# Recommender tower on one core: the turned embeddings kept feature by feature

## The edit

`rows_t` is laid out as chunk, table, sample instead of chunk, sample, table. What writes it now writes runs of 128 adjacent samples; before, an eviction of a whole table wrote single elements 27 apart, and an eviction of a group wrote runs of four (or three). The matmul of one sample now reads its 26 weight columns and its 26 moving columns 128 elements (512 bytes) apart; before, they were adjacent. The number of instructions, the waits and the order of the steps stay as they are.

```diff
-        rows_t = sb("rows_t", [P, CHUNKS, P, NF])
+        rows_t = sb("rows_t", [P, CHUNKS, NF, P])
...
             c, first, end = GROUPS[n]
-            return copy(rows_t[:, c, :, first:end],
-                        turned_ps[turn_at["group", n] % 2][:, 0:end - first, :].rearrange("d f b -> d b f"))
+            return copy(rows_t[:, c, first:end, :], turned_ps[turn_at["group", n] % 2][:, 0:end - first, :])
...
                     for s in range(SQ):
-                        sample = rows_t[:, c, SQ * m + s, :]
+                        sample = rows_t[:, c, :, SQ * m + s]
                         last = nc.tensor.matmul(fill_bank(x)[QUAD * s:QUAD * s + NF - 1, k, 1:NF],
                                                 sample[:, 0:NF - 1], sample[:, 1:NF], start=True, stop=True)
...
-                    nc.scalar.copy(rows_t[:, 1:, :, k].rearrange("d c b -> d (c b)"),
-                                   turned_ps[turn_at["whole", k] % 2][:].rearrange("d a b -> d (a b)")[:, 0:B1]
-                                   ).then_inc(act_turned, 1)
+                    nc.scalar.copy(rows_t[:, 1:, k, :],
+                                   turned_ps[turn_at["whole", k] % 2][:, 0:CHUNKS - 1, :]).then_inc(act_turned, 1)
```

## What the kernel has to compute

```python
e = jnp.stack([tbl_0[ids[:, 0]], ..., tbl_26[ids[:, 26]]], axis=1)      # 512 x 27 x 128
dot = jnp.einsum('bnd,bmd->bnm', e, e)                                  # 512 x 27 x 27
z = dot.reshape(512, 27 * 27)[:, [i * 27 + j for j in range(1, 27) for i in range(j)]]
h = jnp.concatenate([z, dense_ctx], axis=1)                             # 512 x 367
h = jnp.maximum(h @ W_top1 + b_top1, 0.0)                               # 512 x 512
h = jnp.maximum(h @ W_top2 + b_top2, 0.0)                               # 512 x 256
y = h @ W_top3                                                          # 512 x 1
```

## Where the time went without the edit

| what | value |
|---|---|
| time, median of 3 runs (lowest to highest) | 152.67 us (152.18 to 153.21) |
| the profiled execution: span in the trace | 150.7 us |
| TensorE matmuls busy (share of the span) | 97.0 us (64%) |
| TensorE weight loads busy | 87.9 us (58%) |
| VectorE busy | 63.5 us (42%) |
| ScalarE busy | 67.1 us (45%) |
| GpSimd busy | 72.0 us (48%) |
| chain that ended last: SyncE's queue, DMA, TensorE, ScalarE | 30%, 28%, 25%, 6% |
| TensorE's matmuls of the dot products, 1024 records | 12.2 us |

### Profiler output for the unedited kernel

The page is one execution under the profiler, slowest core; times in us unless marked ns, Lnnn a source line. Parts: engine busy times, 40 slices in busy tenths (PEclk is TensorE's granted clock), DMA queues, the critical chain, the costliest instruction groups (busy, mean ns, idle before and its releaser), DMA issues.

```text
span 150.7 us, 3455 instructions
## 1 busy us (share of the span) xinstructions
PE 97.0 (64%) x1476; PEld 87.9 (58%) x1476; DVE 63.5 (42%) x95; ACT 67.1 (45%) x141; POOL 72.0 (48%) x79
## 2 busy tenths in 40 slices
PE   0007693208581956666078989788489968976993
PEld 0007681108471946565077879776379957966982
DVE  2337232754728145360456495901151325243321
ACT  3207315483919064640749578553160325422410
POOL 4777777787777777674710637777300000000000
PEclk9999978655998577869956999999955999999999
DMA  1544444444448974444433431211100000000000
GB/s 35 128 157 152 160 153 158 158 158 159 155 158 215 227 181 152 148 148 143 159 125 128 149 114 58 62 52 53 49 4 0 4 4 0 4 4 4 0 0 1
DMA packets 7472, 14.76 MB, mean 98 GB/s; under 512 B 2409, under 2 KB 4421, under 8 KB 7458
## 3 DMA queue, kind: packets, MB, share of 16 engines
q1 hardware_dynamic: 5154, 9.84, 19.7%
q0 software_dynamic: 2304, 4.72, 11.2%
HBM read 14.55 MB, written 0.00 MB: 97 GB/s over the span
## 4 chain that ended last, share of the span: by engine, by line
SPq 30%; DMA 28%; PE 25%; ACT 6%; issue 6%; DVE 3%; DVEq 0%; ACTq 0%
DMA table_sb<-in_tbl 28%; SPq L273 16%; SPq L271 13%; PE prod_ps L360 5%; PE turned_ps L331 4%; PE mlp_ps_dve L386 4%; PE mlp_ps_act L386 3%; PE mlp_ps_act L398 2%; PE turned_ps L386 2%; ACT rows_t L546 2%; PE mlp_ps_dve L398 2%; PE turned_ps L398 1%; DVE flipped_ps L448 1%; DVE table_lo L500 1%; ACT distance L569 1%
## 5 line engine op out<-in xcount | busy, mean ns | idle before, releaser
L304 POOL DMA_INDIRECT rows<-in_tbl,ids_sb x72 | 71.3, 990 | 34.3 <-issue 19.8
L331 PE MATMUL turned_ps<-onehot,table_hi 125*128 125x384 f32 x96 | 29.3, 439 | 38.3 <-ACT rows_t L546 24.8
L331 PEld LDWEIGHTS turned_ps<-onehot,table_hi 125*128 125x128 f32 x96 | 22.3, 253 | 41.3 <-ACT rows_t L546 27.1
L500 DVE TENSOR_TENSOR table_lo<-table_sb,table_hi 125x1024 fp32r<-125x1024 f32 x12 | 14.7, 1227 | 44.1 <-ACT table_hi L560 44.1
L508 DVE TENSOR_TENSOR onehot<-ids_wide,flipped_ps 125x1152 fp32r<-125x1152 int32 x24 | 31.4, 1347 | 4.3 <-DMA ids_wide<-in_ids_whole 4.3
L560 ACT CAST table_hi<-table_sb 125x1024 fp32r<-125x1024 f32 x12 | 12.6, 1046 | 39.7 <-DMA table_sb<-in_tbl 39.7
L331 PE MATMUL turned_ps<-onehot,table_lo 125*128 125x384 f32 x96 | 27.1, 416 | 0.1
L331 PEld LDWEIGHTS turned_ps<-onehot,table_lo 125*128 125x128 f32 x96 | 23.1, 250 | 0.3 <-DVE table_lo L500 0.3
L360 PE MATMUL prod_ps<-rows_t 128*26 128x26 f32 x1024 | 12.2, 191 | 7.0 <-issue 5.1
L360 PEld LDWEIGHTS prod_ps<-rows_t 128*26 128x26 f32 x1024 | 10.4, 103 | 9.3 <-issue 6.4
L344 PE MATMUL turned_ps<-ident,rows 128*128 128x128 f32 x72 | 12.7, 306 | 4.3 <-ACT rows_t L546 4.3
(11 more groups left out here) (44 smaller groups left out, 58.9 us busy)
## 6 DMA issues: line engine op xcount, KB each, us to landing
table_sb<-in_tbl SPq DMA_DIRECT2D x12, 500.0 KB
ids_wide<-in_ids_whole SPq DMA_DIRECT2D x12, 187.5 KB
rows<-in_tbl,ids_sb POOLq DMA_INDIRECT x72, 3.9
w_sb<-in_w SPq DMA_DIRECT2D x1, 768.0 KB, 12.8
w_sb<-in_w SPq DMA_DIRECT2D x1, 512.0 KB, 12.1
ids_sb<-in_ids SPq DMA_DIRECT2D x1, 36.0 KB, 1.8
packed<-in_dense SPq DMA_DIRECT2D x1, 32.0 KB, 8.0
w_sb<-in_w SPq DMA_DIRECT2D x1, 1.0 KB, 10.4
```

The costliest lines, as they stand in the source:

```text
L304: nc.gpsimd.indirect_dma_start(out=rows[:, c % ROWBUFS, slot, :], out_offset=None, in_=tables[slot][:, :], in_offset=bass.IndirectOffsetOn ...
L331: last = nc.tensor.matmul(ps[:].rearrange("d a b -> d (a b)")[:, 0:B1], part[:, k % PARTBUFS, b * P:(b + 1) * P], onehot[:, k % PARTBUFS, ...
L500: nc.vector.tensor_tensor(table_lo[:, k % PARTBUFS, :], table_sb[:, k % TABLEBUFS, :], table_hi[:, k % PARTBUFS, :].bitcast(F32), ALU.subt ...
```

## Measured

Slower: a run takes 7.6% more time than it did.

| | before | after |
|---|---|---|
| time, median of 4 runs each (lowest to highest) | 152.43 us (152.13 to 153.21) | 163.81 us (162.49 to 165.13) |
| ratio after to before, 95% interval | | 1.0762 (1.0681 to 1.0843) |
| span of the profiled execution | 150.7 us | 161.8 us |
| products of samples, TensorE matmuls busy | 12.2 us | 30.9 us |
| idle time of TensorE's matmuls before these products, put down to "issue" | 5.1 us | none listed |

The change makes the kernel 7.6% slower. The ratio compares the faster executions only, and the profiled one of after, at 165.13 us, is not among them: it lies 1.6% above the fastest.

The account below looks back on a forecast made before the run. Waits for tables and their buffers bound the kernel up to 91 us, then ScalarE's evictions and TensorE's products. About plus 3.8 us for three chunks' products, less 1.1 us for evictions, gave 155.3 us, range 151.0 to 162.0.

Parts of the forecast that it names:

- a gain of 1.1: Three ScalarE evictions of whole tables on the chain, written contiguously, save 0.37 us each, 1.1 us on the three.
- the price of a strided record: TensorE's products of samples: records double to about 25 ns with columns 512 bytes apart, a chunk taking 6.3 us.
- The upper end: Products of a chunk: about 9 us where the stall adds to slower records, plus 3.2 us a chunk.
- only three chunks lie in the way: Up to 91 us the change ends no wait; only products of three chunks behind the tables cost more, 1.8 to 9.6 us.
- ScalarE's usual eviction of a whole looked-up table: Writing 384 elements contiguously instead of at a stride of 27 takes about 0.53 us instead of 902 ns.
- The stall within a chunk's products: TensorE's 1.97 us stall between a chunk's records either hides under slower records or adds to them.
- The three charged chunks: Products of the three chunks behind the tables: plus 0.6 to 3.2 us each, likelier near the low end.
- The case for the other side: Strided reads cost TensorE nothing, each fp32 element being worked on longer than fetched; only the 1.1 us stays, giving 151.6 us.

## Review

### Why the prediction was wrong

The forecast was 155.3 us, with a range of 151.0 to 162.0; the kernel took 163.81 us. Slower was right, and the size too small by a factor of about four: plus 2.6 us forecast, plus 11.4 us measured.

**The main cause.** Each product of a sample reads 26 weight columns and 26 moving columns exactly 512 bytes apart, and such reads took TensorE 2.5 times as long: all products together were busy for 30.9 us instead of 12.2, and short stretches of 64 records took 2.4 to 2.5 us instead of 0.73. With the adjacent reads put back alone, behind the same new evictions, they took 12.1 us and the kernel 150.68 us (the kernel before 151.21 us beside it). With the reads left strided but one element of padding per feature, 516 bytes instead of 512, they took 18.5 us and the kernel 151.38 us. So it is this distance, and only in a smaller part that the elements are apart at all. That elements at this distance queue for the same part of the memory is argued from these runs and not shown.

Between the two traces, 11.1 us apart, the products of chunks 1 to 3 cost 8.0 us where 3.8 was forecast, and the stretch up to them 5.1 us where a gain of 1.1 was forecast; 2.0 us came back by the clock. So two steps failed.

**The step that failed: the price of a strided record.** The prediction let records double to about 25 ns, by the ratio that ScalarE's strided write showed, which gave a chunk of 6.3 us. They took 30.2 ns in the mean, and chunks 1 to 3 took 8.78, 7.22 and 6.71 us. The 25 ns are about twice the 12.4 ns of 34 records; twice the 15.2 ns of the other 222 would have been 30. Strided weights alone made the products 21.9 us, strided moving columns alone 21.5 us: each side costs some 9.6 us of busy time, and the two add. A ratio seen on another engine, writing at a distance of 108 bytes, was no measure of reads at 512. The upper end was also added up wrongly: 6.3 us and a stall of 1.97 us make 8.3 us a chunk and not about 9.

**The second step that failed, and the dearer one: only three chunks lie in the way.** The prediction held that up to 91 us nothing that the change touches ends a wait, and charged chunks 1 to 3. The products of chunk 0 run between the last whole tables, from 84 us on; their three stretches grew from 3.3 us (1.83, 0.73 and 0.73) to 8.9 us (3.94, 2.52 and 2.43). The products of chunk 1 began at 108.52 us, 5.1 us later than before and 6.4 us later than with the adjacent reads put back alone. The chains that ended last show these 6.4 us, first with the strided reads, then with the adjacent ones (start us, us, what):

```profile
84.63 3.83 ACT table_hi L558
...
91.45 2.52 PE prod_ps L359 x45
93.97 1.05 PE turned_ps L343 x4
95.02 3.46 PE turned_ps L330 x16
...
98.92 2.36 PE prod_ps L359 x36
```

```profile
85.31 1.05 ACT table_hi L560
...
89.35 0.60 PE prod_ps L361 x43
89.96 0.34 PE prod_ps L361 x10
90.31 0.59 PE turned_ps L343 x4
90.89 2.79 PE turned_ps L330 x16
...
94.12 0.66 PE prod_ps L361 x51
```

Here `table_hi` is ScalarE's cast of a loaded table, `turned_ps` TensorE's lookups and turns, and `prod_ps` the products. The cast takes 2.8 us more, the two stretches of products 1.6 and 1.7 us more, and TensorE's matmuls between them 1.1 us more, while the chain set out 0.7 us earlier. Those matmuls ran at a granted clock of 0.50 and then 0.80, partly at the 1.2 GHz level, instead of 1.00, after products that followed a pause of 1.66 us; what lowered the clock is open. TensorE works through its list in order, so the matmuls of the last whole tables stood behind these products, and a wait for tables that ends at 91 us left slack for the old length only.

**A term that was missing: other engines wait.** Beside the strided products a ScalarE cast of 1.05 us took 3.82 us, a copy of 0.59 us took 6.03 us, and a VectorE comparison of 1.35 us took 3.52 us, each until about the end of the products beside it. The cast stands on the chain of after shown above. With adjacent reads or with one element of padding no copy of a group passed 0.73 us. The Trainium skill, "SBUF — State Buffer", section "Who interferes with whom", has it that "PE and ACT never wait on anyone". This trace differs: ScalarE's copy of 6.03 us beside TensorE's reads, and 0.59 us without them, and the measurement decides.

**What held.** ScalarE's usual eviction of a whole looked-up table into `rows_t` fell from 902 to 460 ns (0.53 us forecast), and with the reads put back alone the products of chunk 1 began 1.3 us earlier than before. The stall within a chunk's products, 1.97 us in chunk 1 of before, did hide under slower records: the matmuls' idle time put down to "issue" was 5.1 us before, and none is listed after. The three charged chunks cost 3.0, 2.8 and 2.2 us more, inside the 0.6 to 3.2 us each that was named, but not near its low end as forecast. In this pair of profiles 2.0 us came back between chunks 1 and 2, where the granted clock was 0.65 before and 1.00 after; that belongs to the profile of before and not to the layout, since with the reads put back this stretch took 7.9 us at 1.00 too.

**The case for the other side**, that strided reads are free and 151.6 us results, was wrong for 512 bytes. It comes near the padded layouts, 0.2 us above the kernel before at 516 bytes and 1.0 us below it at 528 where it said 1.1 below, but not for its reason: their products took 18.5 and 16.5 us, and the stall hid part of that.

### What to carry to other kernels

Before a layout makes TensorE read column by column, look at the distance in bytes: at 512 one element of padding per row was worth 7% here (ratio to the kernel before 1.0062 with it, 1.0762 without), and at 528 bytes the new layout came out slightly faster than the old one (0.9931, 0.9888 to 0.9973). Charge a slower TensorE step wherever its instructions stand in the queue, also where they fill gaps that look like slack, and look among the neighbours for single operations far above their usual length, which a mean hides.

### What the runs showed of the hardware

- The price of a strided read depends on the distance: busy time of the same 1024 records was 12.1 us for adjacent elements, 16.5 us at 528 bytes, 17.9 at 576, 18.5 at 516 and 30.9 at 512. The Trainium skill, "Advanced Engine Details and Errata", section "SBUF Cachelines", gives lines of 16 bytes and a penalty where each access falls on a different one. The trace agrees that each padded distance costs more than adjacent elements; elements are on different lines at 512 and at 516 alike, and 30.9 against 18.5 us shows a second price that a line of 16 bytes alone does not account for.
- Reads of TensorE at 512 bytes held up operations of ScalarE and VectorE, but not all. Two operations of after, both beside the products of chunk 2 (125.14 to 132.36 us), in the timeline:

```profile
125.25 1.69 ACT L611 ACTIVATE h_sb<-mlp_ps_act,b_sb 128x128 f32<-128x128 f32 x1 [1.49 <-PE mlp_ps_act L397]
...
128.69 0.51 ACT L420 COPY prods<-prod_ps 128x208 f32<-128x208 f32 x1 [1.75 <-PE prod_ps L359]
```

  The first usually takes 0.37 us and was stretched; the second kept its usual 0.5 us. Both read PSUM and write SBUF. What tells them apart was not tried and stays open. GpSimd's gather of 91.31 us took 2.50 us instead of the usual 0.94, and the longest of before 1.61; whether the products or VectorE's long comparison beside it held it up is open too.
